# One stage's PSUM banks and piece order, and the local branch's division and bias

**Trace summary.** How to read it: one execution, slowest core, us unless ns; L and a number is a source line. 1 busy time by engine, 2 the same in 40 slices (tenths; PEclk the granted TensorE clock), 3 DMA queues, 4 the chain that set the end, 5 groups by cost and what they waited for, 6 DMA issues and landing times. The chain is left out here.

```text
span 5803.5 us, 65932 instructions
## 1 busy us (share of the span) xinstructions
PE 4088.9 (70%) x17366; PEld 2920.9 (50%) x17366; DVE 3300.4 (57%) x7234; ACT 2760.9 (48%) x5982; POOL 3108.6 (54%) x3084
## 2 busy tenths in 40 slices
PE   6799966665957788345657785968886792666676
PEld 3466645444945555212235542955554682333465
DVE  3344445665765677789744687246667116555543
ACT  4466643331335777445433553325664222777533
POOL 3366767771555777355530573517774213777433
PEclk9899987775977888689978797987886796777888
DMA  5333353335654444354340331654443323777357
GB/s 167 115 115 115 115 99 104 104 105 158 206 138 126 123 120 110 74 160 146 114 90 5 79 59 37 212 138 108 112 112 85 118 72 102 210 210 210 82 169 220
DMA packets 437945, 717.51 MB, mean 124 GB/s; under 512 B 151847, under 2 KB 317102, under 8 KB 433056
## 3 DMA queue, kind: packets, MB, share of 16 engines
q1 hardware_dynamic: 292053, 367.30, 22.1%
q0 software_dynamic: 142000, 341.11, 21.5%
q10 hardware_dynamic: 3530, 4.89, 0.2%
HBM read 565.66 MB, written 153.60 MB: 124 GB/s over the span
## 5 line engine op out<-in xcount | busy, mean ns | idle before, releaser
L598 PE MATMUL ps<-msg,same 128*125 128x256 f32 (+1 forms) x2496 | 949.0, 534 | 533.3 <-DMA msg<-rel_rows,src_rel 218.5
L598 PEld LDWEIGHTS ps<-msg,same 128*125 128x125 f32 x2496 | 576.4, 253 | 830.4 <-DVE msg L731 272.9
L494 POOL DMA_INDIRECT rec<-rec,slot_i x391 | 380.2, 972 | 246.1 <-DVE rec L485 156.3
L574 POOL DMA_INDIRECT msg<-d_lin,src_i x416 | 394.4, 948 | 196.1 <-issue 97.0
L855 POOL DMA_INDIRECT msg<-d_gat,src_i x416 | 405.6, 975 | 135.8 <-issue 90.4
L574 POOL DMA_INDIRECT msg<-rel_rows,src_rel x416 | 398.6, 958 | 142.8 <-issue 82.9
L574 POOL DMA_INDIRECT msg<-d_gat,src_i x416 | 394.8, 949 | 133.7 <-issue 98.2
L2898 PE MATMUL ps_y<-pr,ident 128*128 128x447 f32 (+1 forms) x448 | 213.8, 603 | 270.7 <-DVE pr L2949 270.7
L424 PE MATMUL ps_f<-w,hs 128*128 128x256 f32 x1568 | 367.4, 388 | 2.9 <-DVE hs L473 2.9
L1999 ACT ACTIVATE hid<-ps_h,w 128x128 f32<-128x128 f32 x572 | 209.8, 368 | 318.1 <-PE ps_h L1950 292.2
L424 PEld LDWEIGHTS ps_f<-w,hs 128*128 128x128 f32 x1568 | 291.8, 191 | 113.0 <-issue 75.6
(11 more groups left out here) (622 smaller groups left out, 10012.1 us busy)
## 6 DMA issues: line engine op xcount, KB each, us to landing
w<-in_L_ffn_packed SPq DMA_DIRECT2D x170, 514.0 KB
fil<-rec SPq DMA_DIRECT2D x104, 512.0 KB
rows<-bc_d SPq DMA_DIRECT2D x96, 447.0 KB
rel_rows<-row SPq DMA_DIRECT2D x25, 896.0 KB
got<-answered SPq DMA_DIRECT2D x30, 560.0 KB
ahead<-in_L_ffn_packed SPq DMA_DIRECT2D x8, 2052.0 KB
lo_rows<-ffn_lo_r SPq DMA_DIRECT2D x32, 500.0 KB
msg<-d_gat,src_i POOLq DMA_INDIRECT x832
```

Source lines behind the costliest of these rows:

```text
L494: nc.gpsimd.indirect_dma_start(k.rec, bass.IndirectOffsetOnAxis(slot_i[0:rows, c:c + 1], 0), rec[0:rows, g % R, j, :], None).then_inc(sent ...
L574: nc.gpsimd.indirect_dma_start(msg[:, g % R, j, :], None, table, bass.IndirectOffsetOnAxis(idx[:, n:n + 1], 0)).then_inc(msg_in[g % R], 16)
L598: nc.tensor.matmul(ps[:, j, 0:width], same[:, g % 2, j, :], msg[:, g % R, j, 0:width], start=True, stop=True).then_inc(mm, 1)
```

**Timings so far.**

| what | before |
| --- | --- |
| time, median of 3 runs | 5807.31 us (5805.4 to 5808.9) |
| profiled execution: time, span | 5805.23 us, 5803.5 us |
| busy share of the span: PE, DVE, ACT, POOL | 70%, 57%, 48%, 53% |
| joint stage: first gather issued, first and last pass of the sums | at 1786.56, 1796.0 and 2383.5 us |
| a pass of the sums (L916): shortest, median, longest | 382, 383, 797 ns |
| TensorE's granted clock, 1790 to 1850, 1850 to 1950, 2250 to 2350 us | 0.69, 0.91, 0.81 |
| local branch: first and last vector instruction | 2386.54 and 2466.06 us |

**Reference program.**

```python
# attention: per edge, weight = max(exp terms of source and target), summed at the target
agg = segment_sum(weight * h[src], dst)            # numerator, 256 wide
den = segment_sum(weight, dst)                     # one number a head
h_local = layer_norm(elu(agg / (den + 1e-16) + gat_b + x), ln_local_g, ln_local_b)
# scan inputs: xs = x[perm]
xc, z = split(xs @ in_proj_w.T)                    # then a convolution over 4 nodes and silu
dbc = silu(conv(xc)) @ x_proj_w.T
dt = softplus(dbc[:, :16] @ dt_proj_w.T + dt_proj_b)
```

**Patch.** In the joint stage the PSUM tile of the sums grows from three banks to four, one for each block of a group. The edge weights no longer have a bank of their own and lie behind the targets' values in that bank, so `targets` of the next group waits until the weights have been used. In TensorE's loop `numbers` and `inputs` move behind `sums`. In the local branch GpSimd's addition of the bias to the rows goes away. VectorE divides all groups first and adds the bias to the quotients, before the first group of rows is needed. The bias is loaded first, gamma and beta after the rows.

```diff
@@ attention_and_inputs
-        ps, ps_b, ps_v, weight = s.ps("ps", [P, 3, 512]), s.ps("ps_b", [128, G * 128]), s.ps("ps_v", [128, 512]), s.ps("weight", [128, G, heads])
+        ps, ps_b, ps_v = s.ps("ps", [P, G, 512]), s.ps("ps_b", [128, G * 128]), s.ps("ps_v", [128, 512])
+        weight = ps_v[:, G * H2:G * (H2 + heads)].rearrange("p (g h) -> p g h", g=G)
@@ TensorE, targets(g)
                     pe.wait_ge(pick_done, g + 1)
                     if g:
-                        pe.wait_ge(both_done, g)
+                        pe.wait_ge(ready, g)
@@ TensorE, sums(g)
                     for j in range(G):
                         n = g * G + j
-                        if n >= 3:
-                            pe.wait_ge(added, n - 2)
-                        nc.tensor.matmul(ps[:, n % 3, 0:width], same[:, g % 2, j, :], msg[:, g % R, j, 0:width], start=True, stop=True).then_inc(mm, 1)
+                        if g:
+                            pe.wait_ge(added, n - G + 1)
+                        nc.tensor.matmul(ps[:, j, 0:width], same[:, g % 2, j, :], msg[:, g % R, j, 0:width], start=True, stop=True).then_inc(mm, 1)
@@ TensorE, loop over groups
                 for g in range(LAST):
-                    if g + 2 < NGB:
-                        numbers(g + 2)
-                    inputs(g)
                     if g + 1 < NGB:
                         targets(g + 1)
                     if g < NGB:
                         sums(g)
+                    if g + 2 < NGB:
+                        numbers(g + 2)
+                    inputs(g)
@@ VectorE, sums(g)
-                        nc.vector.tensor_tensor(into, into, ps[:, n % 3, 0:width], ALU.add).then_inc(added, 1)
+                        nc.vector.tensor_tensor(into, into, ps[:, j, 0:width], ALU.add).then_inc(added, 1)
@@ local_branch, SyncE
-                for q, v in enumerate((gamma, beta, bias)):
-                    sp.dma_start(consts[:, q, :], v.partition_broadcast(P)).then_inc(loaded, 16)
+                sp.dma_start(consts[:, 2, :], bias.partition_broadcast(P)).then_inc(bias_in, 16)
                 for g in range(GROUPS):
                     for lo, hi in SPLIT:
                         sp.dma_start(rows[lo:hi, span(g), :], xn_rows[lo:hi, span(g), :]).then_inc(rows_in[g], 16)
+                for q, v in enumerate((gamma, beta)):
+                    sp.dma_start(consts[:, q, :], v.partition_broadcast(P)).then_inc(loaded, 16)
@@ local_branch, GpSimd
-            @block.gpsimd
-            def _(pool):
-                pool.wait_ge(loaded, 48)
-                for g in range(GROUPS):
-                    pool.wait_ge(rows_in[g], 32)
-                    nc.gpsimd.tensor_tensor(rows[:, span(g), :], rows[:, span(g), :], wide(2), ALU.add).then_inc(raised, 1)
@@ local_branch, VectorE
-                def add(g):
+                def share(g):
                     for t in range(g * STEP, (g + 1) * STEP):
                         c.step(nc.vector.tensor_tensor(agg[:, t, 0:D].rearrange("p (h d) -> p h d", h=heads), agg[:, t, 0:D].rearrange("p (h d) -> p h d", h=heads),
                                                        inv[:, t, :].unsqueeze(2).to_broadcast([P, heads, HD]), ALU.mult))
                     c.wait()
-                    dve.wait_ge(raised, g + 1)
+                    c.step(nc.vector.tensor_tensor(agg[:, span(g), 0:D], agg[:, span(g), 0:D], wide(2), ALU.add))
+
+                def add(g):
+                    dve.wait_ge(rows_in[g], 32)
                     nc.vector.tensor_tensor(rows[:, span(g), :], agg[:, span(g), 0:D], rows[:, span(g), :], ALU.add).then_inc(summed, 1)
...
+                dve.wait_ge(bias_in, 16)
+                for g in range(GROUPS):
+                    share(g)
+                c.wait()
                 add(0)
```

More of the change, by code:

```diff
@@ L1062, in scaled @@
                     dve.wait_ge(both_done, g + 1)
-                    nc.vector.tensor_tensor(weight[:], both[:, :, 0:heads], both[:, :, heads:H2], ALU.max).then_inc(weighed, 1)
+                    nc.vector.tensor_tensor(weight, both[:, :, 0:heads], both[:, :, heads:H2], ALU.max).then_inc(weighed, 1)
                     dve.wait_ge(weighed, g + 1)
-                    nc.vector.tensor_copy(msg[:, b, :, D:D + heads], weight[:])
+                    nc.vector.tensor_copy(msg[:, b, :, D:D + heads], weight)
                     m = msg[:, b, :, 0:D].rearrange("p g (h d) -> p g h d", h=heads)
-                    nc.vector.tensor_tensor(m, m, weight[:].unsqueeze(3).to_broadcast([128, G, heads, D // heads]), ALU.mult).then_inc(ready, 1)
+                    nc.vector.tensor_tensor(m, m, weight.unsqueeze(3).to_broadcast([128, G, heads, D // heads]), ALU.mult).then_inc(ready, 1)
                 def sums(g):
@@ L2502, in local_branch @@
         veps, rstd, shift = s.sb("veps", [P, NT]), s.sb("rstd", [P, NT]), s.sb("shift", [P, NT])
-        loaded, chain, raised, summed, lows, highs, used, var, sd, shifted, normed, done, stored = (
-            s.sem(n) for n in ("loaded", "chain", "raised", "summed", "lows", "highs", "used", "var", "sd", "shifted", "normed", "done", "stored"))
+        loaded, chain, bias_in, summed, lows, highs, used, var, sd, shifted, normed, done, stored = (
+            s.sem(n) for n in ("loaded", "chain", "bias_in", "summed", "lows", "highs", "used", "var", "sd", "shifted", "normed", "done", "stored"))
         rows_in = [s.sem(f"rows_in{g}") for g in range(GROUPS)]
@@ L2588, in _ @@
                 nc.vector.scalar_tensor_tensor(shift[:], mv[:, :, 0], -1.0, rstd[:], ALU.mult, ALU.mult).then_inc(shifted, 1)
-                dve.wait_ge(loaded, 48)
+                dve.wait_ge(loaded, 32)
                 for g in range(GROUPS):
```

**Outcome.** Slower: a run takes 2.4% more time than it did.

The changed kernel takes 5949.14 us (median of 8 runs, 5944.52 to 5956.49); the kernel before takes 5810.37 us beside it. The ratio is 1.0237, with a 95% interval of 1.0226 to 1.0248: 139 us slower.

What follows compares the result with a forecast made beforehand. The prediction took a closed one-group ring between TensorE and ScalarE to pace the joint stage: 5807 us, plus 50 for that stage, minus 12 for the local branch, gives 5845 us, range 5795 to 5885.

Steps and rivals of the forecast that it cites:

- Its sum for that stage: Joint stage: 580 us for 103 groups against 588 before, plus 45 and 20 us, taken as 50 us longer.
- The length of the ring: Joint stage, sums round to the next sums through numbers, far, pick, off and same: 5.63 us a group.
- ScalarE's heaviest pieces: Joint stage, once in twelve groups: Exp, two Squares, Silu and two table loads overrun the sums' time, 20 us in all.
- the lower clock: TensorE's sums in the joint stage: three groups in ten run slower, each 1.5 us longer, adding 45 us.
- a thinner TensorE load: Joint stage: less TensorE work may give some time back; no size of its own, counted within the 50 us.
- The banks' waits: Joint stage: TensorE's 90.3 us of waits for the vector adds are mostly slack under GpSimd's gather pace.
- The local branch: Local branch: shorter divisions save 15 us, the first add ends about 2408 instead of 2405.8; gain about 12 us.
- The first add: Local branch: it starts later, as divisions and five bias adds need 16 us from the bias's landing; ends about 2408.
- The strongest other way: Joint stage: ring hides under the gathers' pace, tail shrinks 15 to 20 us, kernel takes 5775 us; chance of faster 0.14.

**Why the prediction was wrong.**

The prediction named the cause and the direction rightly, with 5845 us for 5949 us: the joint stage (attention and the scan's inputs) was to grow by 50 us and grew by 152.5. Its sum for that stage is the step that failed.

**The main cause, shown.** The stage works through 104 groups of edges. In each, TensorE spreads the edges' numbers over the partitions; ScalarE makes of them first "far", then the matrix "pick", and after that, by way of "off", the matrix "same"; TensorE's sums of the group need "same". The change moved the numbers' matmul behind the sums. ScalarE takes the numbers, by its own order, before it makes the "same" that the next sums wait for. That closes a ring of sums, numbers, far, pick, off, same and sums, and no group can be shorter than it. The order change alone, made in the kernel before, took 5970.85 us against 5801.89; the full change with only the order put back took 5773.73. With only the numbers put back at the front and the branch's pieces left behind, it was 5780.72, in one run.

Before, 56 of the last 100 groups, counted from one "far" to the next, were shorter than 5.45 us, and together they gave back 54.8 us against 5.50 each. After the change not one is: the shortest takes 5.50 us.

**The length of the ring** was forecast at 5.63 us and is 5.50 at the full clock. This step held.

**The step that failed is the sum made of it.** The prediction took 103 rings, 580 us, added 20 us for ScalarE's heaviest pieces of the scan branch and 45 us for the lower clock, and lowered the result a little, to 50 us over the old stage. In the last 100 groups the time above 5.50 us each came to 167.2 us. One term was left out and one was too small:

- *Left out: the turns in which TensorE's input matmuls wait for a copy on ScalarE.* The 20 us for ScalarE's heaviest pieces held: six groups of 8.34 to 8.65 us lie 18.6 us over the ring. But six more took 10.3 to 12.7 us and lie 36.4 us over it, and the prediction had nothing for them. They stood in the old trace as well, six groups of 11.0 to 12.8 us, where short groups elsewhere made up for them: the eight periods of twelve groups took 4.9 to 6.1 us a group in the mean before, and 7.0 to 7.3 after. One such turn after, of 12.6 us:

```profile
2267.59 0.69 ACT L942 ACTIVATE far<-ps_b,minus_p 128x512 f32<-128x512 f32 x1 [2.63 <-PE ps_b L922]
...
2270.65 0.57 ACT L967 ACTIVATE turned_c<-ps_in 128x500 f32<-128x500 f32 x1
...
2271.37 3.67 PE L886 MATMUL ps_in<-turned_c,w 128*128 128x500 f32 x4 [3.82 <-ACT turned_c L967]
...
2276.40 3.54 PE L917 MATMUL ps<-msg,same 128*125 128x260 f32 x8
...
2280.20 0.69 ACT L942 ACTIVATE far<-ps_b,minus_p 128x512 f32<-128x512 f32 x1 [8.97 <-PE ps_b L922]
```

- *Too small: the clock.* The share of slow groups was put at three in ten, and a thinner TensorE load was even expected to give something back. It did the opposite. The granted clock in 1850 to 2350 us fell from 0.86 to 0.78, and the mean pass of the sums rose from 466 to 546 ns; passes of over 600 ns were 192 of 832 before and 471 of 832 after. The groups between 5.6 and 8.2 us lie 112.2 us over the ring's length. With eight unread matmuls a group laid into the wait, in one run, the clock was 0.94, 83 passes were slow, and such groups lie 31.7 us over it, while the groups over 8.2 us still lie 58.7 over it (55.0 without those matmuls). Of the 31.7 us, 13.3 stand in the six groups right behind ScalarE's heaviest ones, 7.5 to 7.9 us long: all eight passes of the sums took over 600 ns in each of them, so part of the clock's cost was left even there. So some 80 us, an estimate from the 112.2 and the 31.7, went with the clock, where 45 were forecast. The whole stage came down by 77.0 us. With four such matmuls, at a clock of 0.88, near that of the old kernel, it came down by 43.9 and stayed 108.6 us over the old one: that much is left of the closed ring when the clock is about the same, with the unread matmuls' own time in it. TensorE was busy for 379 us of these 500 at 0.78, 405 at 0.86 in the kernel before, 417 at 0.88 with four and 451 at 0.94 with eight. The Trainium skill, "TensorE: Matmul & The Clock Gate", section "Part 1: The HAM clock gate", says that "activity releases the throttle". The traces agree with it in these four windows: the clock rose with TensorE's busy time.

**The banks' waits** (for the vector adds, 90.3 us before) were called mostly slack under the gathers' pace. That was a little too low: with TensorE's order put back the stage is 13.7 us shorter than before, and in the closed ring four banks and the shared one are together worth 21.0 us (the stage takes 773.6 us with the old banks, 752.6 with the new ones).

**The local branch** was to gain 12 us and gained 11.1. The reasons held: the divisions swollen to 9.81 us beside GpSimd's addition went back to 1.76 us a group. The first add was to end 21.5 us after the branch's start and ended after about 23.4, some 2 us late. The divisions and bias adds took 16.1 us, as forecast (16). What came later was the bias: with 1.5 us for the add itself, the forecast leaves about 4 us for its landing, and it let VectorE go on 5.81 us after the branch's start.

**The strongest other way** was 5775 us, if the ring hid under the gathers' pace. With TensorE's order put back the kernel took 5773.73 us against 5801.89 for the kernel before beside it: 28 us less, where 32 were forecast, and the stage was 13.7 us shorter, where 15 to 20 were forecast. That forecast was nearly sound for the rest of the change; that the two times lie within 2 us of each other is in part luck.

**What to carry to other kernels.**

Where two engines serve each other in a loop, walk once round from an instruction to its own next turn, through each engine's program order too, and count how many groups the way spans: over one group, its length is the pace of the loop; over two, half of it. Then ask not only whether the mean pace allows it, but whether a late group can be caught up afterwards, since a closed ring has no shorter turn that could make up for a delay. Look in the old trace for every group that runs late, whichever engine makes it late, and not only for the heaviest pieces of one engine. And price TensorE's work by the clock that the new idle time will leave it, not by that of the old trace.

**What was not expected of the hardware.**

The clock's answer to load was stronger than expected, and made matmuls pay whose results nobody reads: four a group of 448 bf16 columns took 49 us off the changed kernel, eight took off 71 us in one run. Both stayed slower than the kernel before. The bias of the local branch, issued first at 2534.51 us, let VectorE go on only at 2540.36, 5.85 us later, with the rows' transfers issued right behind it; whether these slowed it was not tried.
